# Macaron block on one core: the upper-layer products of the feed-forward part move to even slots and a score bank, the joined value and output weights to the end of the slot and the bank of transposes

## The edit

The upper products write a bank of the scores (`S2[:, m % 2, :]`) and stand, in usual blocks, in even slots only, which have no scores; they now come after the value products of the slot. They wait for the slot's first exponentials, and the next slot's scores wait for VectorE's read of them. The joined products write the bank of transposes, after ScalarE has read it, and the next slot's transposes wait for VectorE's copy. VectorE reads the fills near the end of its slot; an empty write that signalled the end of the copy is gone. The last blocks' steps move forward, and each half has two slots fewer. The slots of `xnh` and `xnl` stay in usual blocks.

```diff
--- before.py
+++ after.py
@@ -44,14 +44,14 @@
 QKR_RING, XTF_RING, WQ_RING = 7, 5, 2 * GROUPS
 
 USUAL = dict(stats=(21, 25, 29, 33), rstd=(34,), newton=(35,), xn=(36, 37), xnT=(39, 40, 43, 44), xnh=(45,), xnl=(46,),
-             up=(47, 48, 49, 52, 53, 54), gelu=(50,), down=(58, 62, 66, 70))
+             up=(46, 48, 50, 52, 54, 56), gelu=(50,), down=(58, 62, 66, 70))
 BLOCK_21 = dict(USUAL, down=(57, 58, 61, 62))
-BLOCK_22 = dict(USUAL, up=(47, 48, 49, 51, 52, 53), down=(55, 56, 57, 58))
-BLOCK_23 = dict(stats=(20, 24, 28, 32), rstd=(33,), newton=(33,), xn=(34, 34), xnT=(35, 36, 37, 38), xnh=(38,), xnl=(39,),
-                up=(39, 40, 41, 43, 44, 45), gelu=(42,), down=(46, 47, 48, 49))
+BLOCK_22 = dict(USUAL, up=(46, 47, 48, 49, 50, 51), gelu=(48,), down=(54, 55, 56, 57))
+BLOCK_23 = dict(stats=(20, 24, 28, 32), rstd=(33,), newton=(33,), xn=(33, 34), xnT=(34, 35, 36, 37), xnh=(37,), xnl=(37,),
+                up=(38, 39, 40, 41, 42, 43), gelu=(40,), down=(44, 45, 46, 47))
 WVO_AT, WVLOAD_AT, TAB_AT, W1_AT, ROWS_AT = 10, 15, 37, 40, 6
 WQHI_AT, WQLO_AT, WQLOAD_AT = (20, 28, 36, 44), (22, 30, 38, 46), (12, 20, 28, 36)
-FIRST, END = -4, SLOTS + 34
+FIRST, END = -4, SLOTS + 32
 NEG = -1.0e30
 NORM = 1.0 / math.sqrt(128.0)
 TABLES = "natural_log_exp_and_others"
@@ -138,6 +138,11 @@
 
 
 SEG, FILL = running(has_segment), running(has_fill)
+
+
+def bank_read(h, m):
+
+    return max((FILL[h, k] for k in range(FIRST, m) if k % 2 == m % 2 and up_item(k) is not None), default=0)
 
 
 def fills(B, k):
@@ -255,7 +260,7 @@
         wq_in = [sem(f"wq_in{i}") for i in range(2)]
         wv_in = sem("wv_in"); rows_in = sem("rows_in"); w1_in = sem("w1_in"); w2_in = [sem(f"w2_in{i}") for i in range(2)]
         wq_high = sem("wq_high"); wq_ready = sem("wq_ready"); w1_high = sem("w1_high"); w1_ready = sem("w1_ready")
-        wvo_half = sem("wvo_half"); scores_half = sem("scores_half"); wvo_ready = sem("wvo_ready"); tab_ready = sem("tab_ready")
+        wvo_half = sem("wvo_half"); scores_half = sem("scores_half"); tab_ready = sem("tab_ready")
 
         xT_full = sem("xT_full"); xT_high = sem("xT_high"); xT_low = sem("xT_low")
         qk_done = sem("qk_done"); squared = sem("squared"); rotprod_done = sem("rotprod_done"); rot_added = sem("rot_added")
@@ -343,7 +348,7 @@
                 l = layer_at(m, WVLOAD_AT)
                 if l is not None and h * LAYERS + l + 1 < ALL_LAYERS:
                     L = h * LAYERS + l
-                    sp.wait_ge(wvo_ready, GROUPS * (L + 1))
+                    sp.wait_ge(fill_read, FILL[h, LAYER * l + WVO_AT + GROUPS - 1])
                     load_wv(L + 1)
                 l = layer_at(m, ROWS_AT)
                 if l is not None and h * LAYERS + l + 1 < ALL_LAYERS:
@@ -496,8 +501,6 @@
                         pe.wait_ge(wq_ready, q + 1)
                     if n >= 2:
                         pe.wait_ge(rotprod_done, N(n) - 1)
-                    if m > FIRST and has_fill(h, m - 1):
-                        pe.wait_ge(fill_read, FILL[h, m - 1])
                     mm(QK2[:, n % 2, :], XTH[:, T % 2, :], WQH[:, q % WQ_RING, :], start=True, stop=False)
                     mm(QK2[:, n % 2, :], XTH[:, T % 2, :], WQL[:, q % WQ_RING, :], start=False, stop=False)
                     mm(QK2[:, n % 2, :], XTL[:, T % 2, :], WQH[:, q % WQ_RING, :], start=False, stop=True).then_inc(qk_done, 1)
@@ -539,17 +542,11 @@
                     pe.wait_ge(rot_ready, N(s) + 1)
                     if s >= 1:
                         pe.wait_ge(qkT_ready, N(s))
+                    if wvo_item(m - 1) is not None:
+                        pe.wait_ge(fill_read, FILL[h, m - 1])
                     for i in range(4):
                         last = tr(TPS_[:, i * P:(i + 1) * P], QKR[:, s % QKR_RING, i * P:(i + 1) * P], IDF[:, :])
                     last.then_inc(rotT_done, 1)
-
-                bank = QK2[:, (m + 1) % 2, :]
-
-                def bank_free():
-                    if slot_active(m - 1):
-                        pe.wait_ge(rotprod_done, N(m - 1) + 1)
-                    elif FILL[h, m] > 1:
-                        pe.wait_ge(fill_read, FILL[h, m] - 1)
 
                 wi = wvo_item(m)
 
@@ -558,7 +555,7 @@
                     dims = slice(DH * hh, DH * hh + DH)
                     for pr in range(2):
                         q, i = 2 * g + pr, 2 * hh + pr
-                        last = mm(bank[:, i * P:(i + 1) * P], WVT[dims, q, :], WO[dims, q, :], start=True, stop=True, skip_group_check=True)
+                        last = mm(TPS_[:, i * P:(i + 1) * P], WVT[dims, q, :], WO[dims, q, :], start=True, stop=True, skip_group_check=True)
                     return last
 
                 def score(s, hh, pr, w):
@@ -591,6 +588,8 @@
                     pe.wait_ge(qkT_ready, N(s) + 2)
                     if s >= 2:
                         pe.wait_ge(exp_done, N(s))
+                    if up_item(m - 1) is not None:
+                        pe.wait_ge(fill_read, FILL[h, m - 1])
                     for b in range(2):
                         mm(S2[:, b, 0:GH * KEYS], IDB[:, :], MASK[:, kind, :], start=True, stop=False, skip_group_check=True)
                     scores(s, 0).then_inc(scores_half, 1)
@@ -621,13 +620,29 @@
                     scores(s, 1).then_inc(scores_done, 1)
 
                 if wi is not None:
-                    bank_free()
+                    if slot_active(m - LAG_T):
+                        pe.wait_ge(qkT_ready, N(m - LAG_T) + 1)
                     if wi[1] == 0:
                         pe.wait_ge(wv_in, 32 * (h * LAYERS + wi[0] + 1))
                     joined(0).then_inc(wvo_half, 1)
+                s = m - LAG_V
+                if slot_active(s):
+                    l, T, g = s // LAYER, s // GROUPS, s % GROUPS
+                    if s >= 1:
+                        pe.wait_ge(v_ready, N(s))
+                    if s % LAYER < GROUPS:
+                        pe.wait_ge(fill_read, FILL[h, LAYER * l + WVO_AT + g])
+                    for w in range(WINS):
+                        for i in range(GH):
+                            last = mm(VPS[i * WIN:(i + 1) * WIN, w * P:(w + 1) * P], XTF[:, T % XTF_RING, w * WIN:(w + 1) * WIN], WVO[:, i, g, :],
+                                      start=True, stop=True, skip_group_check=True)
+                    last.then_inc(v_done, 1)
+
                 u = up_item(m)
                 if u is not None:
-                    bank_free()
+                    pe.wait_ge(exp_done, N(min(m - LAG_EXP, SLOTS - 1)) + 1)
+                    if bank_read(h, m):
+                        pe.wait_ge(fill_read, bank_read(h, m))
                     b, k, part = u
                     B = h * HBLOCKS + b
                     if k == 0 and part == 1:
@@ -635,22 +650,9 @@
                         if b % CT == 0:
                             pe.wait_ge(w1_ready, 4 * (B // CT + 1))
                     wh, wl = [w[:, part, k * P:(k + 1) * P] for w in (W1H, W1L)]
-                    mm(bank, wh, XNH[:, :], start=True, stop=False)
-                    mm(bank, wh, XNL[:, :], start=False, stop=False)
-                    mm(bank, wl, XNH[:, :], start=False, stop=True).then_inc(fill_done, 1)
-
-                s = m - LAG_V
-                if slot_active(s):
-                    l, T, g = s // LAYER, s // GROUPS, s % GROUPS
-                    if s >= 1:
-                        pe.wait_ge(v_ready, N(s))
-                    if s % LAYER < GROUPS:
-                        pe.wait_ge(wvo_ready, GROUPS * (h * LAYERS + l) + g + 1)
-                    for w in range(WINS):
-                        for i in range(GH):
-                            last = mm(VPS[i * WIN:(i + 1) * WIN, w * P:(w + 1) * P], XTF[:, T % XTF_RING, w * WIN:(w + 1) * WIN], WVO[:, i, g, :],
-                                      start=True, stop=True, skip_group_check=True)
-                    last.then_inc(v_done, 1)
+                    mm(S2[:, m % 2, :], wh, XNH[:, :], start=True, stop=False)
+                    mm(S2[:, m % 2, :], wh, XNL[:, :], start=False, stop=False)
+                    mm(S2[:, m % 2, :], wl, XNH[:, :], start=False, stop=True).then_inc(fill_done, 1)
 
                 if wi is not None:
                     pe.wait_ge(wvo_half, GROUPS * (h * LAYERS + wi[0]) + wi[1] + 1)
@@ -936,26 +938,6 @@
                     dve.wait_ge(summed, N(n) + 1)
                     dve.tensor_scalar(SSC[:, T % 2, :, :], SS[:, T % 2, :, :], 1e-24, None, ALU.max).then_inc(rn_guard, 1)
 
-                u = up_item(m)
-                if u is not None:
-                    b, k, part = u
-                    l = b // CT
-                    dve.wait_ge(fill_done, FILL[h, m])
-                    made, bias = QK2[:, (m + 1) % 2, :], B1[:, k, l, part:part + 1]
-                    if part:
-                        dve.tensor_scalar(GS[:, k, :], made, bias, None, ALU.add).then_inc(fill_read, 1)
-                    else:
```

(29 more changed lines are left out.)

## The computation

```python
def attn_layer(x, Wqkv, qs, ksc, Wo):          # x: 2 x 1024 x 128, windows of 32 rows
    q, k, v = split(x @ Wqkv)                  # 16 heads of 64
    q, k = rotate(l2norm(q) * qs), rotate(l2norm(k) * ksc)
    return local_attention(q, k, v) @ Wo       # own window and the one before it

def ffn_layer(x, g, bln, W1, b1, W2, b2):
    xn = layernorm(x) * g + bln
    a, gate = split(xn @ W1 + b1)              # W1: 128 x (2 * 341)
    return a * gelu(gate) @ W2 + b2

for i in range(6):
    x = attn_layer(shift_tokens(x), ...) + x
    x = ffn_layer(shift_tokens(x), ...) + x

x = x + 0.5 * ffn(layernorm(x))                # this is the six-layer stack
x = x + global_attention(layernorm(x))
x = x + 0.5 * ffn(layernorm(x))
```

## The kernel as it stood

| | |
|---|---|
| time, median of 3 runs | 3782.93 us (3781.73 to 3785.0) |
| profiled execution, its own time | 3774.58 us |
| its span in the trace | 3772.8 us |
| mean granted TensorE clock | 0.983 of full speed |
| PE (TensorE matmul) busy | 3438.2 us, 91% |
| DVE (VectorE) busy | 2933.2 us, 78% |
| ACT (ScalarE) busy | 2823.3 us, 75% |
| POOL (GpSimd) busy | 2369.5 us, 63% |
| chain that ended last | PE 43%, ACT 26%, issue 13%, POOL 10%, DVE 7% |

### One profiled run, no edit

How to read it: one execution, slowest core, us unless ns; L and a number is a source line. 1 busy time by engine, 2 the same in 40 slices (tenths; PEclk the granted TensorE clock), 3 DMA queues, 4 the chain that set the end, 5 groups by cost and what they waited for, 6 DMA issues and landing times.

```text
span 3772.8 us, 175219 instructions
## 1 busy us (share of the span) xinstructions
PE 3438.2 (91%) x72227; PEld 2589.7 (69%) x72227; DVE 2933.2 (78%) x8365; ACT 2823.3 (75%) x10178; POOL 2369.5 (63%) x3082
## 2 busy tenths in 40 slices
PE   5999999999999999999668999999999998998997
PEld 4776776776777777776446777777777776776775
DVE  6887887887887887886457887887887887887884
ACT  3887887887887887787226887787887887887884
POOL 5775775675675676674006765765765765775662
PEclk9999999999999999999889999999999999999998
DMA  3001001000100100100001001001001001000000
GB/s 84 17 14 27 16 11 31 18 12 21 28 10 20 28 14 20 27 13 8 3 5 38 10 17 30 13 16 28 17 16 28 16 17 27 17 16 10 10 11 16
DMA packets 167544, 73.28 MB, mean 19 GB/s; under 512 B 117720, under 2 KB 164320, under 8 KB 166752
## 3 DMA queue, kind: packets, MB, share of 16 engines
q1 hardware_dynamic: 166752, 62.07, 6.6%
HBM read 35.81 MB, written 1.05 MB: 10 GB/s over the span
## 4 chain that ended last, share of the span: by engine, by line
PE 43%; ACT 26%; issue 13%; POOL 10%; DVE 7%; DMA 0%; SPq 0%; POOLq 0%; DVEq 0%; ACTq 0%
ACT PR L743 13%; PE b_v L651 9%; PE b_out L614 5%; PE b_s L575 5%; POOL QKR L426 4%; PE b_t L543 3%; PE b_qk L501 3%; ACT SQ L752 3%; PE b_pt L529 3%; PE b_qk L638 2%; PE b_s L595 2%; ACT VR L727 2%; ACT GS L796 2%; PE b_qk L502 2%; PE b_qk L503 2%
## 5 line engine op out<-in xcount | busy, mean ns | idle before, releaser
L743 ACT ACTIVATE PR<-b_s,BIAS,RN 128x64 f32<-128x64 f32 x3072 | 1212.7, 426 | 58.7 <-DVE BIAS L884 46.7
L426 POOL TENSOR_TENSOR QKR<-QKC,QKS 128x512 f32<-128x512 f32 x768 | 982.0, 1279 | 14.3 <-DVE QKS L902 12.0
L727 ACT ACTIVATE VR<-b_v 128x512 f32<-128x512 f32 x768 | 479.7, 625 | 583.7 <-PE b_v L651 583.1
L651 PE MATMUL b_v<-WVO,XTF 128*32 128x128 f32 x24576 | 833.0, 275 | 4.0 <-ACT VR L727 3.5
L420 POOL TENSOR_TENSOR PR<-PR,RSUM 128x256 f32<-128x256 f32 x768 | 472.1, 615 | 474.5 <-DVE RSUM L964 474.0
L651 PEld LDWEIGHTS b_v<-WVO,XTF 128*32 128x32 f32 x24576 | 649.8, 110 | 129.5 <-issue 98.4
L743 ACT ACTIVATION_READ_ACCUMULATOR PR<-b_s,BIAS,RN 128x1 f32 x3072 | 700.1, 228 | 0.0
L437 POOL TENSOR_TENSOR XTL<-XTF,XTH 128x128 fp32r<-128x128 f32 x192 | 87.7, 457 | 841.4 <-ACT XTH L779 733.8
L900 DVE TENSOR_TENSOR QKC<-b_qk,TABC 128x512 f32<-128x512 f32 x768 | 527.3, 687 | 80.6 <-ACT SQ L752 57.1
L752 ACT ACTIVATE SQ<-b_qk 128x512 f32<-128x512 f32 x768 | 485.5, 632 | 75.6 <-PE b_qk L503 75.5
L931 DVE TENSOR_REDUCE SS<-SQ 128x8 f32<-128x512 f32 x768 | 517.6, 674 | 0.0
(11 more groups left out here) (140 smaller groups left out, 6051.4 us busy)
## 6 DMA issues: line engine op xcount, KB each, us to landing
WQR<-wqkv SPq DMA_DIRECT2D x48, 256.0 KB, 3.1
XSA<-X SPq DMA_DIRECT2D x384, 32.0 KB
XSA<-X SPq DMA_DIRECT2D x384, 31.8 KB
WVT<-wvt SPq DMA_DIRECT2D x12, 512.0 KB, 4.5
WO<-wo SPq DMA_DIRECT2D x12, 512.0 KB, 5.5
XSA<-X SPq DMA_DIRECT2D x336, 0.2 KB
W<-w SPq DMA_DIRECT2D x12, 341.0 KB, 3.3
W<-w SPq DMA_DIRECT2D x12, 128.0 KB
```

The costliest lines, as they stand in the source:

```text
L426: pool.tensor_tensor(QKR[:, n % QKR_RING, :], QKC[:, n % 2, :], QKS[:, n % 2, :], ALU.add).then_inc(rot_added, 1)
L651: last = mm(VPS[i * WIN:(i + 1) * WIN, w * P:(w + 1) * P], XTF[:, T % XTF_RING, w * WIN:(w + 1) * WIN], WVO[:, i, g, :], start=True, stop= ...
L727: A(VR[:, (s // GROUPS) % 2, s % GROUPS, :], VPS[:, :], ACT.Copy).then_inc(v_ready, 1)
L743: e = A(PR[:, s % 4, :, i, :], S2[:, s % 2, i * KEYS:(i + 1) * KEYS].rearrange("p (a b) -> p a b", a=2), ACT.Exp, bias=BIAS[:, s % 2, i:i ...
```

## Expected

TensorE, 91% busy, was taken to bound the kernel in the slots touched; 3783 - 90 - 10 + 25 + 163 = 3871 us, some 10 us back, so 3860 us, range 3800 to 3895.

## Measured

New time over old: 1.0195, so slower.

The changed kernel takes 3856.1 us (median of 4 runs, 3850.1 to 3864.1) against 3782.3 us before, a ratio of 1.0195 (95% interval 1.0175 to 1.0216): about 74 us slower.

A forecast was written before the change was run, and what follows sets the result against it.

The forecast's parts named there:

- The stall: First upper product at the end of slot 46 waits 3.5 us for GpSimd's low half; times 46 blocks, 163 us added.
- The feared rival: ScalarE reaches the copy some 2.5 us earlier in slot 46, Gelu's stall shrinks: about 3750 us; chance of faster 0.12.
- The waits removed: TensorE's waits for the old bank (48.0 and 16.3 us, smaller relatives) and 8.3 us for the low half: about 90 us go.
- 10 us in the tails: Two slots fewer in each tail give back about 10 us.
- their 48.0 us of waits: Next slot's first product waited 48.0 us for the empty write behind the joined weights; counted within the 90 us removed.
- After the Gelu: Product waits for first exponentials, value products for their bank: about the old 72.9 us or longer, some 25 us over all blocks.
- the two forecast waits: After the Gelu: the product waits for the first exponentials, and the value products ahead of it wait for their bank.
- 10 us back: ScalarE catches up during the stall, so the next slot's scores wait less for it: some 10 us off the sum.

## Afterwards

### Why the prediction was right: one wait, a slot too early

The kernel became 74 us slower, as forecast (3860 us forecast, 3856.1 us measured). The main cause is one instruction's place on GpSimd. The low half of the upper layer's input is made behind the low half of the next tile, which waits for a copy at the end of ScalarE's slot; the change moved its reader from slot 47 to the end of slot 46 and left it where it was. TensorE then stood for 3.4 to 4.0 us in 42 blocks, 150 us in sum, and with only the order of the two instructions exchanged, the changed kernel took 3639.9 us against 3856.1 us. The same exchange in the kernel before, where the reader stands a slot later, took off 26 us. So the way and its cause were foreseen; that the size came out so close was luck, as the steps show.

The steps, one by one:

- **The stall, forecast at 163 us.** Right in kind and nearly in size. It was read from one block of the kernel before: low half ready at 647.20, TensorE's slot over at 643.64, so 3.56 us (the forecast rounded this to 3.5), times 46 blocks. The trace after shows 150 us, 3.57 us in each of 42 blocks; in the other four, at the ends of the halves, slot 46 has no next tile to split and there is no stall. The runs give 157 us: that is the difference (1.0049 less 0.9633, of 3780 us) between the changed kernel with each stall filled with products that do no useful work and the changed kernel with the two instructions exchanged (some 14 us of it lie in later slots). The feared rival, that ScalarE would reach the copy 2.5 us earlier, did not come: in the same block of the trace after, ScalarE worked without a break from its first exponentials at 651.95 until it reached the copy at 656.02, 5.44 us into the slot, against 5.07 us before.
- **TensorE's clock: left out, and it cost 55 to 74 us.** This is the step that the forecast missed. In that block, after 4 us of idling, the granted clock was 0.56 over the next 6.22 us, and products of 512 columns took 0.63 us where they took 0.39. With 14 useless products in each stall, the clock stayed at 1.00 behind it and the changed kernel took 3795.7 us, though the stall was as long; by the ratios to the kernel before that is 55 us less, net of 17 us by which slots 48 to 57 became longer in that run. The busy time says the same: with the two instructions exchanged TensorE was busy for 3363.8 us, and with the stalls for 3438.2 us, 74 us more for the same products, at a mean clock of 0.955 against 0.980. The Trainium skill, page "TensorE: Matmul & The Clock Gate", section "HAM oscillation — how this bites in real kernels", charges the extra wall time as the time at the low clock, times one half. An estimate by that page: 0.955 with the stalls and 0.974 with the stalls filled are 347 us and 198 us at the low clock, and half of their difference is 74 us. The run measured about 55 us, less than this. By the traces, 63 us and 35 us of that low-clock time fell where TensorE stood idle, with no work to slow down; without them half of the difference is 59 us.
- **The waits removed, forecast at 90 us, with 10 us in the tails, less 25 us after the Gelu.** Mis-sized: 75 us net were forecast, and the changed kernel with the two instructions exchanged is 139 us faster than the kernel before (0.0367 of 3780 us). The forecast counted waits alone, and in the traces only 60 us of the gain are idle time of TensorE (334.6 us before, 274.7 us). The other 74 us are busy time: 3438.2 us before, 3363.8 us, for the same 72227 products at nearly the same mean clock (0.983 and 0.980). Some 46 us of this lie where the upper products now stand directly ahead of the queries' products, all of them of 512 columns: from the start of the third upper product to that of the next product it was 327 ns, with a value product behind it, and is 236 ns; and from the queries' first product to their second it was 340 ns on average and is 312 ns. The joined products, moved alone in the kernel before, gave 29 us (3749.5 us), not their 48.0 us of waits, since 20.5 us came back as a wait for ScalarE to read the bank of transposes. The tails gave 8 us: from the last queries' product to the end it is 97.5 us, before 100.9 us, and between the halves 232.8 us instead of 237.4 us. The rest is the upper products: 1.01 us a block in slots 48 to 51, 1.05 us in slots 52 to 57 and 0.32 us in slots 46 and 47, 100 us over 42 blocks.
- **After the Gelu, forecast 25 us longer.** Wrong in sign. There, in slots 52 to 57, the changed kernel is shorter by 1.07 us a block. The upper product did meet the two forecast waits (62.6 us and 20.9 us), and TensorE's idle time in slot 52 rose by 0.35 us a block. But in slot 53, which has scores, the upper product no longer stands, and there the idle time fell from 0.96 to 0.22 us a block; over the whole kernel the scores' wait for the exponentials fell from 53.0 us in 154 places to 19.3 us in 67. More than half of what slots 52 to 57 gained is again busy time, 0.59 us of 1.07 us a block. Which part of the reordering brings which of these was not tried by itself.
- **10 us back, since ScalarE catches up during the stall.** Not so. With the two instructions exchanged, the slots of a block other than 46 and 47 take 61.25 us against 61.18 us, and in slot 47, whose scores the forecast meant, TensorE's idle time is 0.02 us: there was nothing to give back.

So the size came out within 4 us because two misses cancelled: 55 us of clock that were not counted, and 64 us of gain that were not counted either (the smaller ones, 6 us less of stall and the 10 us that did not come back, also nearly cancel). By the runs it is 3780 - 139 + 157 + 55 = 3853 us; this closes by construction, as each term is the difference of two runs.

One rule of the Trainium skill bears on the cause: "PSUM — Partial Sum Buffer", section "Engine vs sequencer instructions", says that GpSimd's queue is strict first in, first out. The trace agrees: in the block of the times given above, the low half, whose input was ready at 648.4, began at 656.88, straight behind an instruction that waited 5.62 us for ScalarE.

### What to carry to other kernels

When an instruction is moved earlier, look up what feeds it and where that stands in its own engine's order: here a subtraction whose input was ready stood behind a neighbour's wait of 5.6 us, and exchanging two lines turned a loss of 2% into a gain of 3.7%. A small wait that recurs in most blocks (here 8.3 us in 32 cases) shows that the producer is just in time; moving its reader one slot forward made a full stall of it here. A stall on TensorE can cost more than its own length: here some 150 us of standing time brought at least 55 us of half clock behind it. And a list of waits does not show all that a new order is worth: more than half of the gain here was busy time of TensorE, for the same products.

### What the hardware showed beyond that

Useless products kept the clock up here and more than paid for themselves. 14 products of 128x512, 3.49 us of them in each stall, added no time to the stall worth naming (the first upper product starts 7.20 us into its slot against 7.12) and took the granted clock of the slot behind from 0.56 to 1.00. The stall after the Gelu, at 1.39 us and 0.47 us in one block, was followed by the low clock in some blocks only: counted by the third queries' product of the slot behind, which took over 0.5 us, it was 7 of 40 blocks in slot 53, and 36 of 38 in slot 47, behind the long stall.
